# Quantized feed-forward kernel: hidden sums stored and loaded two pairs at a time, with the room of the first weights as two more places

## The chip, the cores and the metric

The kernel runs on one core of one Trainium2 chip. The metric is the device time of one execution in microseconds, lower is better. A core has a TensorE (PE, matmuls), a VectorE (DVE), a ScalarE (ACT), a GpSimd (POOL) and a SyncE (SP) that here only issues transfers. Each engine works through its own list of instructions in order and waits on semaphores; transfers run on 16 DMA engines that all queues share. The SP's transfers are queue q1 of the profile, ACT's are q10.

## The reference

`x` and `ctx` are 32 x 512 x 512 in fp32 (batch, time, features). Two layers are added to `x`, each fed with a layer norm of it. In short:

```python
def _L0_xattn_ref(q, k, v):            # called with q = layernorm(x), k = v = ctx
    kv = jnp.swapaxes(k * v, 0, 1)
    def step(r, kv_t):
        r = 0.9 * r + kv_t
        return (r, r)
    ...
    return q * jnp.swapaxes(rs, 0, 1)

def quant_linear(x, w, b):             # one scale for all of x, one per row of w
    xq, s_in = quant_act_uint8(x)      # s_in = max(x) / 255
    wq, s_w = quant_weight_int8_perchannel(w)
    bq = quant_bias_int32(b, s_in, s_w)
    return jnp.einsum('btd,fd->btf', xq, wq) + bq

x = x + _L0_xattn_ref(_layernorm(x), ctx, ctx)
h = jax.nn.relu(quant_linear(_layernorm(x), w1, b1))    # 2048 hidden features
x = x + quant_linear(h, w2, b2)
```

Both quantizations take one maximum over a whole tensor. So no hidden value can be quantized before the last hidden value is known: the sums of the first product have to be kept somewhere, and they are 32 x 2048 x 512 fp32 numbers, 134 MB.

## The kernel before

The work falls into three stages, and each waits for a maximum of the one before.

**Stage A** (scan and layer norms) reads `x` and `ctx`, scans with matmuls against small matrices of powers of 0.9, and stores the new `x` (`x2_scratch`, 1 MB a batch element). It also turns the weights into `w1T` and `w2T`.

**Stage B** (first product) goes over the 32 batch elements. For each, PE makes 16 hidden blocks of 128 features x 512 times, 4 matmuls each, two blocks at a time: such a *pair* is 128 partitions x 1024 fp32, 512 KB, in two PSUM banks (`hidden`, L893). There are three pairs of banks. ACT copies each pair into SBUF (`keep_sums`, L558), DVE takes its maximum (L746), and SP stores it to `hidden_scratch` (L374). Twelve places in SBUF take the pairs in turn (`hkeep`). A copy into a place waits until the pair that stood there is stored. The 16 pairs of the last two elements, the *held* ones, are not stored; they stay in 16 more places (`hheld`). So 240 pairs are stored.

**Stage C** (second product) takes the elements in *turns*, first the two held ones, then the 30 stored ones. SP loads the stored pairs back (L390) into a ring of all 28 places: the first 12 loads need only the finished stores, and each later one waits until ACT has scaled a pair that frees a place:

```python
hload = places            # 12 of hkeep, then 16 of hheld
NRING = len(hload)
...
if c >= NKEEP:
    sp.wait_ge(h_scaled, 2 * (c - NKEEP + 1))
```

ACT turns each block into quantized fp16 (`hq`, L613, 12 buffers), 16 blocks a turn, and PE runs 64 matmuls a turn on them (L935): for the first and the last four blocks (EDGE = 4) one output tile after the other, so that there four blocks are wanted within 16 matmuls, and in between block by block. DVE scales the result (L794) and adds it to `x2` (L811). ACT also issues, in each turn, the store of an output (L590) and the load of a later turn's `x2` (L594), 1 MB each; a load waits for the store of the same slot, which was issued 18 scalings earlier. These stand in ACT's list between the scalings. At the end four stores of 256 KB (L402) put out the last turn.

`w1T` (16 KB a partition) is read by stage B alone. In stage C nothing uses it.

Of the kernel before, what the change touches and what calls it, by code (L numbers as in the profile page):

```python
# [23 lines left out]
F32 = mybir.dt.float32  # L24
F16 = mybir.dt.float16

P = 128
# [14 lines left out]
HELD = 2  # L42
NXQ = 3
NKEEP = 12
# [17 lines left out]
def build(nc, x, ctx_in, w1, b1, w2, b2, out):  # L62
    NB, S, D = x.shape
# [3 lines left out]
    NF = F // P  # L67
    NU = NB * NI
    ROW = NI * D
    NP2 = NF // 2  # L70
# [6 lines left out]
    stored = list(range(NB - HELD))  # L77
    copied = stored + held
    turns_c = held + stored
    NLOAD = len(stored) * NP2  # L80
# [30 lines left out]
    w2_rows = w2.rearrange("(k p) f -> p k f", p=P)  # L111
    b1_rows = b1.rearrange("(c p) -> c p", p=P)
    b2_rows = b2.rearrange("(k p) -> k p", p=P)
    h_dram = nc.dram_tensor("hidden_scratch", [len(stored), NP2, P, 2 * S], F32, kind="Internal").ap()
    x2_dram = nc.dram_tensor("x2_scratch", [NB, P, ROW], F32, kind="Internal").ap()

    with ExitStack() as es:
        def sb(name, shape, dt=F32):
            return es.enter_context(nc.sbuf_tensor(name, shape, dt))

        def sem(name):
            return es.enter_context(nc.semaphore(name))
# [3 lines left out]
        arena = xq[:, :].bitcast(F32)  # L126

        w1T = sb("w1T", [P, KD, F], F16)
# [51 lines left out]

        PAIR = 2 * S
        o = NXQ * KD * S // 2
        places = [arena[:, at:at + PAIR] for at in range(o, o + 29 * PAIR, PAIR)] + [work[:, 3 * ROW + ROW // 2:4 * ROW]]
        places = [a.rearrange("p (n t) -> p n t", n=2) for a in places]
        xt = [arena[:, at:at + ROW].rearrange("p (i d) -> p i d", i=NI) for at in range(8 * ROW, 16 * ROW, ROW)] + x2t
# [3 lines left out]
        assert NKEEP + HELD * NP2 == len(places)  # L189
        hkeep = places[:NKEEP]  # L190
        hheld = places[NKEEP:]
        hload = places
        NRING = len(hload)
        hq = [xq[:, n * S:(n + 1) * S] for n in range(HQ)]
        g1 = [arena[:, n * D:(n + 1) * D] for n in range(NI)]
        ct = [arena[:, (1 + n) * ROW:(2 + n) * ROW].rearrange("p (i d) -> p i d", i=NI) for n in range(CS)]
# [43 lines left out]
        hid_ready = sem("hid_ready")  # L240
        kept_maxed = sem("kept_maxed")
        h_scales = sem("h_scales")
        h_scaled = sem("h_scaled")
# [2 lines left out]
        out_scales = sem("out_scales")  # L246
        hq_used = sem("hq_used")
        h_copied = sem("h_copied")
        h_stored = [sem(f"h_stored{n}") for n in range(NKEEP)]
        h_loaded = [sem(f"h_loaded{n}") for n in range(NRING)]  # L250
        x2c_loaded = [sem(f"x2c_loaded{n}") for n in range(XC)]
        bias_added = sem("bias_added")
# [15 lines left out]

        def stores_in(n):

            return len(range(n, NLOAD, NKEEP))

        def out_slot(s):

# [43 lines left out]
        @block.sync  # L318
        def _(sp):
            def load_x(j):  # L320
                if j == XS - 1:
                    sp.wait_ge(dve_step, 1)
                if j >= XS:
                    sp.wait_ge(stats2_in, j - XS + 1)
                    x2_is_stored(sp, j - XS)
                sp.dma_start(xt[j % XS], x_rows[j]).then_inc(x_loaded[j % XS], 16)

            def load_weights(m):
                w, k = quarters[m]
                wait_count(sp, w_int, m - 1)  # L330
                if w == 0:
                    sp.dma_start(w_stage[m % 2].rearrange("p (c d) -> p c d", c=4), w1_rows[:, 4 * k:4 * k + 4, :]).then_inc(w_loaded[m % 2], 16)
                else:
                    sp.dma_start(w_stage[m % 2], w2_rows[:, k, :]).then_inc(w_loaded[m % 2], 16)

            def store_x2(b):
                sp.wait_ge(x2_done, tile_at[(b, NI - 1)] + 1)
                sp.dma_start(x2_dram[b], xt[b % XS].rearrange("p i d -> p (i d)")).then_inc(x2_stored[b % XS], 16)

            def load_ctx(j):  # L340
                if j >= CS:
                    sp.wait_ge(scan_ready, scan_at[(j - CS, NI - 1)] + 1)
                sp.dma_start(ct[j % CS], ctx_rows[j]).then_inc(ctx_loaded[j % CS], 16)

            load_ctx(0)
            load_x(0)
            load_x(1)
            for j in range(1, CS):
                load_ctx(j)
                load_x(j + 1)  # L350
            load_weights(0)
            sp.dma_start(brow[:, :], b1_rows).then_inc(b_loaded, 16)
            sp.dma_start(brow2[:, :], b2_rows).then_inc(b_loaded, 16)
            load_x(CS + 1)
            for j in range(NB):
                if j > 0 and j - 1 not in late:
                    store_x2(j - 1)
                if j + LEAD < NB:
                    load_x(j + LEAD)
                for m in weights_at(j + 2):  # L360
                    if m > 0:
                        load_weights(m)
                if j + CS < NB:
                    load_ctx(j + CS)
            if NB - 1 not in late:
                store_x2(NB - 1)

            for n, b in enumerate(stored):
                if order_b[b] in late:
                    store_x2(order_b[b])  # L370
                for q in range(NP2):
                    c = copy_index(b, q)
                    sp.wait_ge(h_copied, c + 1)
                    sp.dma_start(h_dram[n, q], hkeep[c % NKEEP].rearrange("p n t -> p (n t)")).then_inc(h_stored[c % NKEEP], 16)  # L374


            def load_x2c(s):
                sp.wait_ge(x_scaled, (NB - 2) * NI)
                for b in parked:
                    x2_is_stored(sp, b)  # L380
                sp.dma_start(x2c[out_slot(s)].rearrange("p i d -> p (i d)"), x2_dram[order_b[turns_c[s]]]).then_inc(x2c_loaded[out_slot(s)], 16)

            for n in range(NKEEP):
                sp.wait_ge(h_stored[n], 16 * stores_in(n))
            sp.wait_ge(kept_maxed, NLOAD)

            def load_kept(c):
                if c >= NKEEP:
                    sp.wait_ge(h_scaled, 2 * (c - NKEEP + 1))
                sp.dma_start(hload[c % NRING].rearrange("p n t -> p (n t)"), h_dram[c // NP2, c % NP2]).then_inc(h_loaded[c % NRING], 16)  # L390

            for c in range(NKEEP):
                load_kept(c)
            for s in range(HELD, XC):
                load_x2c(s)
            for c in range(NKEEP, NLOAD):
                load_kept(c)

            last = len(turns_c) - 1
            for i in range(NI):  # L400
                sp.wait_ge(out_ready, last * NI + i + 1)
                sp.dma_start(out_rows[order_b[turns_c[last]], :, i, :], x2c[out_slot(last)][:, i, :]).then_inc(tail_stored, 16)  # L402
            sp.wait_ge(tail_stored, 16 * NI)
            for n in range(XC):
                sp.wait_ge(out_stored[n], 16 * len([m for m in range(last) if out_slot(m) == n]))
# [93 lines left out]
        def _(act):  # L499
# [45 lines left out]
            def keep_sums(b, q):  # L545
                c = copy_index(b, q)
                act.wait_ge(hid_ready, b * NP2 + q + 1)
                if b in held:
                    if c == NLOAD:
                        for done in parked:  # L550
                            x2_is_stored(act, done)
                    into = hheld[c - NLOAD]
                else:
                    if c >= NKEEP:
                        act.wait_ge(kept_maxed, c - NKEEP + 1)
                        act.wait_ge(h_stored[c % NKEEP], 16 * (c // NKEEP))
                    into = hkeep[c % NKEEP]
                act.activation(into, pair_banks(b, q), ACT.Copy).then_inc(h_copied, 1)  # L558

# [37 lines left out]
            for c in range(len(copied) * NF):  # L597
                q = c % NF
                pair = c // 2
                if c >= HQ:  # L600
                    before, place = divmod(c - HQ, NF)
                    if place == NF - 1:
                        act.wait_ge(acc_ready, (before + 1) * NI)
                    else:
                        act.wait_ge(hq_used, before * (NF - 1) + place + 1)
                if pair < HELD * NP2:
                    src = hheld[pair]
                else:
                    n = pair - HELD * NP2
                    if c % 2 == 0:  # L610
                        act.wait_ge(h_loaded[n % NRING], 16 * (n // NRING + 1))
                    src = hload[n % NRING]
                act.activation(hq[c % HQ], src[:, c % 2, :], ACT.Relu, bias=hb[:, q:q + 1], scale=hs[:, q:q + 1]).then_inc(h_scaled, 1)  # L613
                s, after = divmod(c - HQ - OUT_AT, NF)
                if after == 0 and 0 <= s < len(turns_c) - 1:
                    store_out(s)
                s, after = divmod(c - HQ - OUT_AT - XBACK, NF)
                if after == 0 and 0 <= s and s + XC < len(turns_c):
                    load_x2c(s + XC)
# [360 lines left out]
```

## Time and profile before

| | |
|---|---|
| median of 3 runs | 1235.2 us (1234.04 to 1237.2) |
| the profiled execution | 1235.45 us |
| its span in the profile | 1233.2 us |
| PE, ACT, DVE busy | 94%, 78%, 71% of the span |
| transfers | 448.76 MB, 364 GB/s over the span |

The span is what the profile shows between the first and the last instruction; 2.25 us of the profiled execution lie around it. PE's busy share is an average over three stages with different limits, so the stages have to be read one by one. The share of DMA can pass 100% a little, since packets of one engine overlap.

### The profile page before, as it was taken

The numbers are of one execution on the slowest core, as the hardware profiler recorded it, in microseconds if no ns is written. First come the engines' busy times: TensorE is split into PE (matmuls) and PEld (weight loads), VectorE is DVE, ScalarE is ACT, GpSimd is POOL, SyncE is SP. The second block draws the span as 40 slices with busy tenths as digits, with TensorE's granted clock in tenths as the row PEclk, the third lists the DMA queues.
The fourth block names the chain that finished last, engine by engine and source line by source line (L and its number), as shares of the span: only waits on it lengthen the run. The fifth ranks groups of instructions, "written<-read, shape, count | busy, mean of one in ns | idle before, by whom it ended". The sixth has DMA issues, their size and how long they took to land.

```text
span 1233.2 us, 15145 instructions
## 1 busy us (share of the span) xinstructions
PE 1155.7 (94%) x5194; PEld 526.5 (43%) x5194; DVE 872.4 (71%) x1273; ACT 955.9 (78%) x1195; POOL 156.1 (13%) x400
## 2 busy tenths in 40 slices
PE   5889788895999999999999998999999999999997
PEld 2334333332444444444444443344444444444443
DVE  6999999995777777777777777555655565556554
ACT  5888799894777777777777775888888788887775
POOL 4466555551000000000000000000000000000000
PEclk9888799997999999999999999899999999999999
DMA  9999999932777999999999977799999999999997
GB/s 389 419 419 400 408 382 387 420 116 106 321 290 286 383 420 374 362 359 358 351 355 354 361 318 289 266 385 417 416 415 415 418 417 412 416 415 415 416 417 291
DMA packets 98133, 448.76 MB, mean 364 GB/s; under 512 B 10740, under 2 KB 10760, under 8 KB 74760
## 3 DMA queue, kind: packets, MB, share of 16 engines
q1 hardware_dynamic: 86536, 363.90, 73.7%
q10 hardware_dynamic: 11520, 83.89, 18.4%
q8 instruction: 41, 0.67, 0.2%
q14 instruction: 36, 0.29, 0.1%
HBM read 254.81 MB, written 192.94 MB: 363 GB/s over the span
## 4 chain that ended last, share of the span: by engine, by line
PE 72%; DVE 10%; DMA 9%; ACT 5%; issue 3%; POOL 1%; ACTq 0%; SPq 0%; POOLq 0%; DVEq 0%
PE ps L893 36%; PE ps L935 30%; DMA xq<-hidden_scratch 5%; DMA xq<-in_ctx_dram 3%; DVE work L656 3%; DVE work L672 2%; PE ps L915 2%; PE ps L865 2%; ACT xq L513 2%; DVE xq L666 2%; PE ps L857 1%; DVE wmax L644 1%; ACT xq L502 1%; DVE work L666 1%; ACT xq L613 1%
## 5 line engine op out<-in xcount | busy, mean ns | idle before, releaser
L935 PE MATMUL ps<-w2T,xq 128*128 128x512 f16 x2048 | 447.1, 380 | 6.7 <-ACT xq L613 6.4
L893 PE MATMUL ps<-xq,w1T 128*128 128x512 f16 x2048 | 449.0, 380 | 1.4 <-DVE xq L755 1.4
L613 ACT ACTIVATE xq<-xq,hb,hs 128x512 f16<-128x512 f32 x494 | 356.6, 800 | 84.8 <-PE ps L935 53.6
L746 DVE TENSOR_REDUCE work<-xq 128x2 f32<-128x1024 f32 x255 | 311.0, 1220 | 126.2 <-ACT xq L558 126.2
L558 ACT ACTIVATE xq<-ps 128x1024 f32<-128x1024 f32 x255 | 260.9, 1023 | 123.6 <-PE ps L893 123.3
L935 PEld LDWEIGHTS ps<-w2T,xq 128*128 128x128 f16 x2048 | 200.3, 98 | 253.5 <-ACT xq L613 13.7
L893 PEld LDWEIGHTS ps<-xq,w1T 128*128 128x128 f16 x2048 | 199.4, 98 | 237.1 <-issue 2.4
L794 DVE TENSOR_TENSOR work<-ps,cs_bc 128x512 f32<-128x512 f32 x128 | 88.4, 691 | 189.3 <-PE ps L935 182.5
L857 PE MATMUL ps<-xq,work 128*128 128x512 f32 x256 | 143.2, 646 | 33.8 <-ACT xq L502 33.6
L865 PE MATMUL ps<-xq,work 128*128 128x512 f32 x192 | 109.1, 652 | 14.7 <-ACT xq L513 14.5
L513 ACT ACTIVATE xq<-ps,ones,cs_bc 128x512 f32<-128x512 f32 x128 | 98.8, 772 | 14.8 <-PE ps L865 13.2
L857 PEld LDWEIGHTS ps<-xq,work 128*128 128x128 f32 x256 | 50.0, 206 | 103.7 <-issue 64.3
L566 ACT ACTIVATE work<-work,qb,zrow 128x512 f16<-128x512 f32 x96 | 76.7, 805 | 9.8 <-DVE qb L737 9.1
L502 ACT ACTIVATE xq<-xq 128x2048 f32<-128x2048 f32 x32 | 61.1, 1908 | 21.3 <-DMA xq<-in_ctx_dram 21.3
L510 ACT ACTIVATE xq<-xq,nmean 128x512 f32<-128x512 f32 x96 | 68.7, 716 | 8.0 <-POOL cs_bc L464 8.0
L666 DVE CUSTOM_DVE_ANT_0 xq<-xq 128x512 f32<-128x512 f32 x96 | 67.6, 704 | 9.7 <-ACT xq L513 9.5
L865 PEld LDWEIGHTS ps<-xq,work 128*128 128x128 f32 x192 | 36.9, 204 | 75.4 <-ACT xq L513 45.4
L672 DVE BATCH_NORM_STATS2 work<-xq 128x6 f32<-128x512 f32 x96 | 65.8, 685 | 0.0
L805 DVE SCALAR_TENSOR_TENSOR work<-work,nmean,bq_bc 128x512 f32<-128x512 f32 x96 | 65.6, 744 | 0.0
L656 DVE BATCH_NORM_STATS2 work<-xq 128x6 f32<-128x512 f32 x96 | 63.6, 674 | 1.6 <-DMA xq<-in_x_dram 1.6
L811 DVE TENSOR_TENSOR work<-work 128x512 f32<-128x512 f32 x96 | 63.5, 682 | 0.0
L755 DVE COPY xq<-ps 128x2048 f16<-128x2048 f16 x32 | 38.9, 1215 | 1.2 <-PE ps L915 1.2
(109 smaller groups left out, 488.5 us busy)
## 6 DMA issues: line engine op xcount, KB each, us to landing
hidden_scratch<-xq SPq DMA_DIRECT2D x240, 512.0 KB, 6.2
xq<-hidden_scratch SPq DMA_DIRECT2D x232, 512.0 KB, 20.4
work<-x_scratch ACTq DMA_DIRECT2D x42, 1024.0 KB, 10.0
xq<-in_ctx_dram SPq DMA_DIRECT2D x32, 1024.0 KB, 9.2
xq<-in_x_dram SPq DMA_DIRECT2D x24, 1024.0 KB, 9.3
x_scratch<-xq SPq DMA_DIRECT2D x24, 1024.0 KB, 7.5
out_dram<-work ACTq DMA_DIRECT2D x24, 1024.0 KB, 8.0
xq<-in_L_ffn_w_dram SPq DMA_DIRECT2D x8, 1024.0 KB, 11.9
```

Source lines behind the costliest of these rows:

```text
L513: act.activation(g1[n % len(g1)], scan_bank(j), ACT.Identity, bias=ones[:, 0:1], scale=rstd1[:, u:u + 1]).then_inc(scan_scaled, 1)
L558: act.activation(into, pair_banks(b, q), ACT.Copy).then_inc(h_copied, 1)
L613: act.activation(hq[c % HQ], src[:, c % 2, :], ACT.Relu, bias=hb[:, q:q + 1], scale=hs[:, q:q + 1]).then_inc(h_scaled, 1)
L656: ins = dve.bn_stats(st1[:, j % RING * NI + i, :], xt[j % XS][:, i, :])
L666: dve.tensor_tensor_reduce(xi, g1[n % len(g1)], xi, 1.0, -3.0e38, ALU.mult, ALU.max, rowmax[:, j % RING * NI + i:j % RING * NI + i + 1]).t ...
L672: ins = dve.bn_stats(st2[:, j % RING * NI + i, :], xt[j % XS][:, i, :])
L746: dve.tensor_reduce(hmax[:, b * NF + 2 * q:b * NF + 2 * q + 2], src, AX.X, ALU.max).then_inc(kept_maxed, 1)
L794: dve.tensor_tensor(ot[:, i % 2, :], acc_bank(s, i), cs2_bc[:, :], ALU.mult).then_inc(acc_read, 1)
L857: last = pe.matmul(scan_bank(j), decay_mat[:, k * P:(k + 1) * P], ct[j % CS][:, k, :], start=(k == 0), stop=(k == NI - 1))
L865: pe.matmul(scan_bank(j), own_mat[:, (i - 1) * P:i * P], ct[j % CS][:, i, :], start=False, stop=True, skip_group_check=True).then_inc(scan ...
L893: last = pe.matmul(bank, w1T[:, k, f * P:(f + 1) * P], xq_rows(b, k), start=(k == 0), stop=(k == KD - 1))
L935: last = pe.matmul(acc_bank(s, i), src[:, i * P:(i + 1) * P], w2T[:, q, :], start=first, stop=final)
```

## The change

Two pairs become one unit, a *double* of 1 MB, 8 KB a partition.

- SP stores two pairs in one transfer once both are copied, into `hidden_scratch` of 30 x 4 doubles; the twelve places are six store buffers with six semaphores.
- The ring of stage C has 15 doubles: six of the store buffers, two in the room of `w1T`, and seven in the first 14 of the held places. The last two held places (one more of the arena and one in `work`) are not loaded into.
- Doubles 0 to 5 are loaded when all is stored, as before. Doubles 6 and 7 wait for the end of the first product (`hid_ready`), double 8 and on for `h_scaled`, four blocks at a time. ACT waits for a load at every fourth block, before at every second.

ACT, PE, DVE and POOL run the same computing instructions as before.

```diff
-    h_dram = nc.dram_tensor("hidden_scratch", [len(stored), NP2, P, 2 * S], F32, kind="Internal").ap()
+    h_dram = nc.dram_tensor("hidden_scratch", [len(stored), NP2 // 2, P, 4 * S], F32, kind="Internal").ap()
...
+        doubles = [arena[:, at:at + 2 * PAIR] for at in range(o, o + 26 * PAIR, 2 * PAIR)]
...
-        hload = places
-        NRING = len(hload)
+        NFIRST = NKEEP // 2
+        w1_room = w1T[:, :, :].rearrange("p k f -> p (k f)").bitcast(F32)
+        doubles[NFIRST:NFIRST] = [w1_room[:, at:at + 2 * PAIR] for at in range(0, 4 * PAIR, 2 * PAIR)]
+        NRING = len(doubles)
+        NFREE = NFIRST + 2
+        NTWO = NLOAD // 2
...
-                for q in range(NP2):
+                for q in range(0, NP2, 2):
                     c = copy_index(b, q)
-                    sp.wait_ge(h_copied, c + 1)
-                    sp.dma_start(h_dram[n, q], hkeep[c % NKEEP].rearrange("p n t -> p (n t)")).then_inc(h_stored[c % NKEEP], 16)
+                    sp.wait_ge(h_copied, c + 2)
+                    sp.dma_start(h_dram[n, q // 2], doubles[c // 2 % NFIRST]).then_inc(h_stored[c // 2 % NFIRST], 16)
...
-                if c >= NKEEP:
-                    sp.wait_ge(h_scaled, 2 * (c - NKEEP + 1))
-                sp.dma_start(hload[c % NRING].rearrange("p n t -> p (n t)"), h_dram[c // NP2, c % NP2]).then_inc(h_loaded[c % NRING], 16)
-
-            for c in range(NKEEP):
+                if NFIRST <= c < NFREE:
+                    sp.wait_ge(hid_ready, NB * NP2)
+                elif NFREE <= c < NRING:
+                    sp.wait_ge(h_scaled, 4 * (c - NFREE + 1))
+                elif c >= NRING:
+                    sp.wait_ge(h_scaled, HELD * NF + 4 * (c - NRING + 1))
+                sp.dma_start(doubles[c % NRING], h_dram[c // (NP2 // 2), c % (NP2 // 2)]).then_inc(h_loaded[c % NRING], 16)
+
+            for c in range(NFIRST):
                 load_kept(c)
             for s in range(HELD, XC):
                 load_x2c(s)
-            for c in range(NKEEP, NLOAD):
+            for c in range(NFIRST, NTWO):
                 load_kept(c)
...
-                        act.wait_ge(h_stored[c % NKEEP], 16 * (c // NKEEP))
+                        act.wait_ge(h_stored[c // 2 % NFIRST], 16 * (c // NKEEP))
...
-                    if c % 2 == 0:
-                        act.wait_ge(h_loaded[n % NRING], 16 * (n // NRING + 1))
-                    src = hload[n % NRING]
+                    two = n // 2 % NRING
+                    if c % 4 == 0:
+                        act.wait_ge(h_loaded[two], 16 * (n // 2 // NRING + 1))
+                    src = doubles[two].rearrange("p (n t) -> p n t", n=4)[:, n % 2 * 2:n % 2 * 2 + 2, :]
```

Where SP passes from the last stores to the loads, its list reads as follows before. L374 is the store of a pair, L390 the load of one, L381 the load of an `x2`; `x15` counts like rows, and what stands in brackets are the semaphores waited for. `xq` is the tensor in which 27 of the places lie, `work` has the last.

```order
109 L374 DMA hidden_scratch<-xq 128x1024 [waits h_copied] x160
...
111 L390 DMA xq<-hidden_scratch 128x1024 x11
...
114 L390 DMA xq<-hidden_scratch 128x1024 [waits h_scaled] x15
115 L390 DMA work<-hidden_scratch 128x1024 [waits h_scaled]
116 L390 DMA xq<-hidden_scratch 128x1024 [waits h_scaled] x27
```

And now (L379 is the store, L399 the load):

```order
109 L379 DMA hidden_scratch<-xq 128x2048 [waits h_copied] x80
...
111 L399 DMA xq<-hidden_scratch 128x2048 x5
...
114 L399 DMA w1T<-hidden_scratch 128x2048 [waits hid_ready] x2
115 L399 DMA xq<-hidden_scratch 128x2048 [waits h_scaled] x13
116 L399 DMA w1T<-hidden_scratch 128x2048 [waits h_scaled] x2
```

There are half as many transfers of twice the size, and two loads stand between the `x2` loads and the first that waits for a scaling.

ACT's copies of stage B, before (L558 the copy of a pair, L566 a quantization of `x`):

```order
441 L558 ACTIVATE xq<-ps 128x1024 [waits h_stored8,kept_maxed,hid_ready]
442 L558 ACTIVATE xq<-ps 128x1024 [waits h_stored9,kept_maxed,hid_ready]
443 L566 ACTIVATE work<-work,qb,zrow 128x512
444 L558 ACTIVATE xq<-ps 128x1024 [waits h_stored10,kept_maxed,hid_ready]
445 L558 ACTIVATE xq<-ps 128x1024 [waits h_stored11,kept_maxed,hid_ready]
```

And now:

```order
446 L567 ACTIVATE xq<-ps 128x1024 [waits h_stored0,kept_maxed,hid_ready] x2
447 L575 ACTIVATE work<-work,qb,zrow 128x512
448 L567 ACTIVATE xq<-ps 128x1024 [waits h_stored1,kept_maxed,hid_ready] x2
449 L575 ACTIVATE work<-work,qb,zrow 128x512
450 L567 ACTIVATE xq<-ps 128x1024 [waits h_stored2,kept_maxed,hid_ready] x2
```

The order is the same; two copies in a row wait for the store of one double, six doubles in turn.

## Rows read from the trace of the kernel before

**Rows 1.** The page: share of the span by engine on the chain that ended last.

```profile
PE 72%; DVE 10%; DMA 9%; ACT 5%; issue 3%; POOL 1%; ACTq 0%; SPq 0%; POOLq 0%; DVEq 0%
```

**Rows 2.** Busy time by stretch: PE, PEld, DVE, ACT, POOL, granted clock, DMA share, GB/s.

```profile
764.00:774.00 10.00, 3.44 (x15) 1.49 (x12) 7.58 (x20) 3.17 (x5) 0.00 (x0) 0.77 0.05 21
774.00:820.00 46.00, 45.71 (x195) 19.82 (x195) 24.09 (x48) 39.12 (x56) 0.00 (x0) 0.94 0.90 323
820.00:1149.00 329.00, 328.89 (x1524) 148.87 (x1522) 185.47 (x285) 269.92 (x375) 0.00 (x0) 1.00 1.02 416
1149.00:1222.00 73.00, 68.69 (x311) 30.13 (x312) 39.05 (x60) 57.41 (x81) 0.00 (x0) 1.00 0.98 398
```

**Rows 3.** Timeline of PE, stage C: start, duration, count, idle before and its releaser.

```profile
789.15 359.74 PE L935 MATMUL ps<-w2T,xq 128*128 128x512 f16 x1666
1149.17 0.39 PE L935 MATMUL ps<-w2T,xq 128*128 128x512 f16 x1 [0.28 <-ACT xq L613]
1149.88 13.77 PE L935 MATMUL ps<-w2T,xq 128*128 128x512 f16 x63 [0.31 <-ACT xq L613]
1164.61 0.39 PE L935 MATMUL ps<-w2T,xq 128*128 128x512 f16 x1 [0.96 <-ACT xq L613]
1165.32 13.77 PE L935 MATMUL ps<-w2T,xq 128*128 128x512 f16 x63 [0.31 <-ACT xq L613]
1179.44 0.39 PE L935 MATMUL ps<-w2T,xq 128*128 128x512 f16 x1 [0.35 <-ACT xq L613]
1180.14 13.77 PE L935 MATMUL ps<-w2T,xq 128*128 128x512 f16 x63 [0.32 <-ACT xq L613]
1194.54 0.39 PE L935 MATMUL ps<-w2T,xq 128*128 128x512 f16 x1 [0.62 <-ACT xq L613]
1195.24 13.77 PE L935 MATMUL ps<-w2T,xq 128*128 128x512 f16 x63 [0.32 <-ACT xq L613]
1209.64 0.39 PE L935 MATMUL ps<-w2T,xq 128*128 128x512 f16 x1 [0.63 <-ACT xq L613]
1210.35 16.79 PE L935 MATMUL ps<-w2T,xq 128*128 128x512 f16 x77 [0.32 <-ACT xq L613]
```

**Rows 4.** Timeline of ACT, the last two turns.

```profile
1208.77 1.52 ACT L613 ACTIVATE xq<-xq,hb,hs 128x512 f16<-128x512 f32 x2 [2.21 <-DMA xq<-hidden_scratch]
...
1221.93 0.81 ACT L613 ACTIVATE xq<-xq,hb,hs 128x512 f16<-128x512 f32 x1 [0.31 <-DMA xq<-hidden_scratch]
```

**Rows 5.** DMA queues and issues, 830 to 1130 us: packets, MB, share of 16 engines' time.

```profile
q1 hardware_dynamic: 21720, 79.10, 65.7%
q10 hardware_dynamic: 6234, 45.44, 36.2%
...
out_dram<-work ACTq DMA_DIRECT2D x15, 1024.0 KB, 8.0
```

**Rows 6.** DMA queues, stage A, 210 to 240 us.

```profile
DMA packets 1716, 12.51 MB, mean 417 GB/s; under 512 B 190, under 2 KB 190, under 8 KB 190
...
q1 hardware_dynamic: 1713, 12.48, 100.7%
```

**Rows 7.** DMA in stage A, 10 to 60 us.

```profile
DMA packets 3679, 20.93 MB, mean 419 GB/s; under 512 B 337, under 2 KB 357, under 8 KB 1381
```

**Rows 8.** Timeline of SP's issues, 735 to 800 us.

```profile
735.51 3.77 SPq L374 DMA_DIRECT2D hidden_scratch<-xq  x3
742.78 5.69 SPq L390 DMA_DIRECT2D xq<-hidden_scratch  x12
748.88 0.32 SPq L381 DMA_DIRECT2D work<-x_scratch  x1
749.60 0.32 SPq L381 DMA_DIRECT2D xq<-x_scratch  x1
774.43 23.05 SPq L390 DMA_DIRECT2D xq<-hidden_scratch  x15
```

**Rows 9.** The chain that ended last, stage B and the passage to stage C.

```profile
741.33 0.89 PE ps L915 x16
742.23 24.19 PE ps L893 x112
766.41 0.02 issue
766.43 1.03 ACT work L558
```

**Rows 10.** Stage B: the store's landing, then waits of 295 to 742 us.

```profile
L374 SPq DMA_DIRECT2D hidden_scratch<-xq x239: 319/320/827, 301.2 to 739.0; - x120
...
DMA to landing us min/median/max: 2.6/6.2/11.6
...
ACT xq L558 <- PE ps L893: 113.2, 152, 2.0
```

**Rows 11.** The chain, one element of stage B.

```profile
712.81 13.81 PE ps L893 x64
```

**Rows 12.** Timeline of DVE and SP at the end.

```profile
1224.59 0.69 DVE L794 TENSOR_TENSOR work<-ps,cs_bc 128x512 f32<-128x512 f32 x1 [5.62 <-PE ps L935]
...
1226.47 4.52 SPq L402 DMA_DIRECT2D out_dram<-xq  x4
```

More of the change, by code:

```diff
@@ L248, in build @@
         h_copied = sem("h_copied")
-        h_stored = [sem(f"h_stored{n}") for n in range(NKEEP)]
+        h_stored = [sem(f"h_stored{n}") for n in range(NFIRST)]
         h_loaded = [sem(f"h_loaded{n}") for n in range(NRING)]
@@ L269, in stores_in @@
         def stores_in(n):
-            return len(range(n, NLOAD, NKEEP))
+            return len(range(n, NTWO, NFIRST))
         def out_slot(s):
@@ L381, in load_x2c @@
                 sp.dma_start(x2c[out_slot(s)].rearrange("p i d -> p (i d)"), x2_dram[order_b[turns_c[s]]]).then_inc(x2c_loaded[out_slot(s)], 16)
-            for n in range(NKEEP):
+            for n in range(NFIRST):
                 sp.wait_ge(h_stored[n], 16 * stores_in(n))
```

## The prediction, made before the changed kernel was run

> **What bounds the kernel now.** I read the chain of waits first, for who holds the end, then the busy time by stretch, for where that changes, then the timeline of PE, for the idle time itself. The chain is PE for 72% and DMA for 9% [rows 1]. In stage B it is an unbroken run of PE: 13.81 us of matmuls and 0.89 us of transposes an element, 14.70 us [rows 9, 11]. ACT, which copies the sums, waits there for PE, 113.2 us in all, never for a store [rows 10]. So stage B has nothing to give by its transfers.
>
> Stage C is different. PE is full from 820 to 1149 us, but the DMA engines are too, at a share of 1.02 and 416 GB/s [rows 2]. A turn moves 8 pairs of 0.524 MB and two transfers of 1.049 MB, 6.29 MB: at 416 GB/s 15.1 us. PE needs 64 matmuls of 0.2158 us (13.77 us less the last one's 0.39, over 62 steps [rows 3]), 13.8 us. DMA is 1.3 us a turn too slow, and lives off what it is ahead. That is used up at 1149 us. From there on PE's long runs start at 1149.88 and 1210.35 us, four turns apart, 15.1 us each, the DMA's pace [rows 3]. PE's idle time before its ten rows is 0.28 + 0.31 + 0.96 + 0.31 + 0.35 + 0.32 + 0.62 + 0.32 + 0.63 + 0.32 = 4.4 us. From 789 to 1149 us it has none: 1665 steps of 0.2158 and a last 0.39 are 359.7 of 359.74 us. **So all that faster or earlier loads can give is 4.4 us**, unless something outside stage C moves.
>
> **Part 1, packets of 8 KB for 4 KB.** From 830 to 1130 us q1 (the loads of pairs, 4 KB a partition) took 65.7% of 16 x 300 us, 3154 us, for 79.10 MB: 39.87 us a MB. q10 (8 KB) took 36.2%, 1738 us, for 45.44 MB: 38.24 us a MB [rows 5]. If q1 came down to q10's price, it would take 3025 us, 129 engine-us less, that is 8.05 us of 306 (300 at a share of 1.02), 2.6%. Over the 400 us of full DMA from 820 us to the last landing at 1221.9 us [rows 2, 4] that is 10.5 us. The other bound is the rate in sum. Stage A, with nearly all its bytes in 8 KB rows, had 417 and 419 GB/s [rows 6, 7] where stage C has 416: 0.7% at best, 2.9 us, and 1.0 us by the 417. In rows 6 a MB cost 38.7 us, which lies between (16 x 30 x 1.007 / 12.48), 1.8% of the total, 7.4 us. I take 7 us, since price by engine time is the closer match (same stage, same reads), and keep 1.0 and 10.5.
>
> The Trainium skill (DMA: Bandwidth & Descriptors, "Why small descriptors are slow (HBM only)") tells of a fixed overhead of about 3 cycles a packet beside one cycle for 32 bytes. As an estimate from that page, 131 cycles twice against 259 make 1.2% of q1's time, some 3 us in place of my 7; the rows show more, but both are enough.
>
> **Part 2, two more places and an earlier start.** Before, 12 loads and two `x2` loads are issued from 742.78 us, and nothing from then to 774.43 us, when the first scalings free a place [rows 8]; the share of DMA is 0.05 from 764 to 774 us [rows 2]. Now doubles 6 and 7 (2.1 MB, 5 us at 416 GB/s) are issued at the end of the first product, 766.4 us [rows 9], into this idle time. But two held places are no longer loaded into. So stored pair n (even) waited for 2n - 22 scalings, and its neighbour for 2n - 20; now both wait for 2n - 24 (the wait of double c is 32 + 4(c - 14) with c = n/2). The loads are ahead by 1 to 2 pairs, at 1.26 us of DMA each 1.3 to 2.5 us; I take 1.9. It is a gain in the stream, since DMA is full from 820 us on.
>
> **Part 3, what doubles cost.** The first pair of a double now waits for its neighbour, and ACT has four blocks to scale where it had two, at 0.75 us each (1.52 us for two [rows 4]). Where PE stalls it wants blocks 14 and 15 of a turn: before, one pair landed at 1208.77 us and gave both in 1.5 us; now it takes 3.0 us. Cost 1.5 us, only where DMA is behind. The first pair of a double is wanted earlier than its neighbour by two blocks, 1.7 us at PE's pace, about what the neighbour takes to come. That is the same effect, so it isn't counted twice. Half the issues (0.32 us each on SP [rows 8]) cost nothing either way, since SP only waits.
>
> **Part 4, six store buffers.** A copy may start when the double stored 12 pairs ago has landed. That store now goes out after its second pair. From there to the copy are 11 pairs of 1.838 us less 1.0 us of copy: 19.2 us, where a store of 512 KB landed in 6.2 us, 11.6 at most [rows 10]. With three pairs of banks PE is hurt 2.6 us later (two pairs of work, 3.7, less the copy of 1.0), so at a landing of 21.8 us. 1 MB moves in 2.5 us against 1.26, so I expect 8 to 13 us, hidden behind PE. The last store lands some 1.3 us later, and so the first loads start nearer 744 us. These have until 772.9 us and more, as stage C begins with held pairs: nothing.
>
> **Part 5, sharing with q10.** The bigger packets of q1 give it a bigger part where both queues have work, so outputs and `x2` may take 10 to 11 us in place of 8.0 [rows 5]. The `x2` load waits on ACT for a store issued 18 scalings, 15.5 us, before. Hidden, by 4.5 us.
>
> **The sum.** DMA is ahead at the end by 7 + 1.9 - 1.5 = 7.4 us more than now, between 0.8 (1.0 + 1.3 - 1.5) and 11.5 (10.5 + 2.5 - 1.5). PE can use 4.4 of it; then it is full from 789 us to its last matmul. The tail behind it (DVE from 1224.59 us, four steps, the stores from 1226.47 us [rows 12]) moves along unchanged. Span 1233.2 - 4.4 = 1228.8 us, execution 1235.45 - 4.4 = 1231.05 us. The profiled execution is 0.25 us above the median of the runs, so 1230.8 us, -0.36%. A measurement here tells some 0.3% (3.7 us) from no change.
>
> **Rivals.**
> - *The loads gain, but less than the stalls.* The summed rates are right (417 to 419 against 416), not the engine time: gain 0.8 to 3.3 us, 1231.9 to 1234.4 us, some stalls stay before 1210 us. For it: the rates themselves. Against: stage A's rows hold weights in shorter rows as well, and reads for another pattern. 18%.
> - *Bytes alone set the rate.* If memory gives 416 GB/s whatever the packets, part 1 is zero, and parts 2 and 3 leave -0.2 to 1.0 us: 1234.2 to 1235.4 us, no change. For it: 416, 417 and 419 GB/s are near each other; against: the unequal price of q1 and q10 in the same stretch. 12%. The Trainium skill (same page, "Where 436 GB/s comes from") has a limit of memory per core of about 358 GB/s, by which size would not matter; this trace's 416 GB/s is above it.
> - *Slower, by the six store buffers.* If a 1 MB store that meets an `x2` load takes twice the 11.6 us, 23.2 us, each such meeting costs PE 23.2 - 21.8 = 1.4 us. It decides from 21.8 us on: once in an element (30 times) it adds 42 us, in a third of them 14 us, 1245 us. Against it: 11.6 us was the longest of 239. 8%.
> - Other losses over 0.3%: 3%.
> - *Stalls gone*, my forecast, own range 1229.8 to 1231.9 us: 59%.
>
> **Numbers.** Faster by over 0.3% is below 1231.5 us: 59% of the forecast, nearly all of its range, and little of the first rival: 0.58. Within 0.3%: 0.31. Slower: 0.11. Range: 1229.5 us (forecast less a scatter of 0.1%) to 1235.0 us, which takes in the first rival and most of the second.
>
> **What would show it.** Right: PE without idle rows between 789 us and its last matmul, near 1222.7 us; ACT's waits for loads, which hold it back now by 2.21 us in a turn [rows 4], rare after 1149 us; q1 near 38.2 to 38.7 us a MB; loads into `w1T` near 766 us; stage B still 14.70 us an element. Wrong: q1 still at 39.9; idle time of PE before blocks 12 to 15 of late turns (loads still behind); ACT's copies waiting for stores (six buffers too few); a store's landing above 19 us. My forecast falls if the loads, not PE, still set the last turns, or if stage B or the passage at 766 to 776 us grows.

## The result and the profile after

| | before | changed |
|---|---|---|
| median of 6 runs | 1235.15 us (1234.04 to 1237.2) | 1229.88 us (1229.07 to 1231.06) |
| profiled execution, its span | 1235.45, 1233.2 us | 1231.06, 1228.8 us |

The ratio is 0.9952, with a 95% interval of 0.9943 to 0.9962. The change is faster by 5.3 us by the medians, 4.7 to 7.0 us by the interval. A ratio is taken over all runs of both kernels, so here and below it isn't exactly that of the two medians.

The chain of the changed kernel no longer holds a load of the hidden sums; PE has 78% of it where it had 72% [rows 1].

```profile
PE 78%; DVE 10%; DMA 5%; ACT 4%; issue 2%; POOL 1%; SPq 0%; POOLq 0%; DVEq 0%; ACTq 0%
```

PE's timeline from the start of its long run in stage C to its last matmul is now one row, where [rows 3] had eleven (start, duration, count):

```profile
790.95 431.83 PE L945 MATMUL ps<-w2T,xq 128*128 128x512 f16 x2000
```

It is the same 2000 matmuls, the last 2000 of stage C's 2048. Before, they went from 789.15 to 1210.35 + 16.79 = 1227.14 us, 437.99 us. So stage C is 6.16 us shorter.

The same stretches as in [rows 2] (PE, PEld, DVE, ACT, POOL, granted clock, DMA share, GB/s):

```profile
764.00:774.00 10.00, 4.65 (x20) 2.07 (x18) 7.29 (x14) 3.07 (x3) 0.00 (x0) 0.88 0.82 329
774.00:820.00 46.00, 44.49 (x187) 19.29 (x188) 23.77 (x53) 40.02 (x56) 0.00 (x0) 0.92 0.78 292
820.00:1149.00 329.00, 329.00 (x1526) 149.12 (x1524) 187.14 (x288) 273.62 (x381) 0.00 (x0) 1.00 1.01 422
1149.00:1222.00 73.00, 73.00 (x340) 33.08 (x339) 40.37 (x63) 54.48 (x76) 0.00 (x0) 1.00 0.90 376
```

The idle DMA time from 764 to 774 us is filled (0.82 for 0.05). The full stretch runs at 422 GB/s for 416. From 774 to 820 us the DMA engines idle more than before (0.78 for 0.90), so of the 3.1 MB that were moved more in the first of these stretches, 1.4 MB are lost in the second: by 820 us the changed kernel is some 1.7 MB ahead. After 1149 us PE has no idle time, and the DMA engines have some.

The queues from 830 to 1130 us, as in [rows 5]:

```profile
q1 hardware_dynamic: 11142, 81.14, 64.8%
q10 hardware_dynamic: 6234, 45.44, 36.1%
...
work<-x_scratch ACTq DMA_DIRECT2D x17, 1024.0 KB, 13.4
out_dram<-work ACTq DMA_DIRECT2D x16, 1024.0 KB, 9.0
```

Half the packets carry the bytes of q1, at 16 x 300 x 0.648 / 81.14 = 38.33 us a MB for 39.87. The stores of outputs land in 9.0 us for 8.0.

SP's issues at the passage, as in [rows 8]:

```profile
745.67 2.98 SPq L399 DMA_DIRECT2D xq<-hidden_scratch  x6
749.08 0.32 SPq L386 DMA_DIRECT2D work<-x_scratch  x1
749.80 0.32 SPq L386 DMA_DIRECT2D xq<-x_scratch  x1
767.89 0.79 SPq L399 DMA_DIRECT2D w1T<-hidden_scratch  x2
777.30 19.93 SPq L399 DMA_DIRECT2D xq<-hidden_scratch  x7
```

The two loads into `w1T` go out at the end of the first product. The stores of stage B land in 3.8 to 10.7 us:

```profile
DMA to landing us min/median/max: 3.8/6.8/10.7
```

Stage C is 6.16 us shorter, but the profiled executions differ by 4.39 us. The other 1.8 us lie ahead, where the change alters nothing: stage B began 0.79 us later, its first 16 matmuls took 0.67 us longer, and the first 45 of stage C 0.33 us. The chain of before, then of after:

```profile
294.74 5.39 PE ps L893 x16
...
775.87 11.73 PE ps L935 x45
```

```profile
295.53 6.06 PE ps L903 x16
...
777.33 12.06 PE ps L945 x45
```

Both places follow a pause of PE, and the granted clock is below full speed there: 0.58 before and 0.50 after from 290 to 300 us, 0.84 and 0.78 from 774 to 792 us. Of the two levels, 2.4 and 1.2 GHz, 0.50 is the lower one throughout, and the others are mixtures. The moment at which the clock rises again differs from run to run. In another kernel below (loads alone, same stage A), the 16 matmuls took 5.05 us. Whole times scatter by 2 us and more (1234.04 to 1237.2 us before), while the length of PE's run of 2000 matmuls can be compared to some tenths: in the four kernels below without a stall of PE it is 431.83 us each time. I use both.

### The profile page after: what moved, and what is told of

Read it like the earlier page. It is cut to its first block, busy times and chain, and to the rows that moved or that the text cites. A ratio compares the mean times of both kernels' runs of the same rounds, so it can differ in the third digit from the quotient of the medians.

```text
span 1228.8 us, 14782 instructions
## 1 busy us (share of the span) xinstructions
PE 1156.1 (94%) x5194; PEld 527.5 (43%) x5194; DVE 872.8 (71%) x1273; ACT 955.2 (78%) x1195; POOL 156.3 (13%) x400
## 4 chain that ended last, share of the span: by engine, by line
PE 78%; DVE 10%; DMA 5%; ACT 4%; issue 2%; POOL 1%; SPq 0%; POOLq 0%; DVEq 0%; ACTq 0%
PE ps L903 36%; PE ps L945 36%; DMA xq<-in_ctx_dram 4%; DVE work L666 3%; DVE work L682 2%; PE ps L925 2%; PE ps L875 2%; DVE xq L676 2%; ACT xq L522 1%; PE ps L867 1%; DVE wmax L654 1%; DVE work L676 1%; ACT xq L511 1%; DMA xq<-in_x_dram 1%; ACT xq L519 0%
## 5 line engine op out<-in xcount | busy, mean ns | idle before, releaser
L623 ACT ACTIVATE xq<-xq,hb,hs 128x512 f16<-128x512 f32 x446 | 321.0, 800 | 68.5 <-PE ps L945 59.4
L623 ACT ACTIVATE xq<-w1T,hb,hs 128x512 f16<-128x512 f32 x64 | 46.5, 800 | 9.8 <-PE ps L945 9.3
```

## The experiments

Each was built from the changed kernel or from the one before, and is compared with the kernel before on the same chip. "The 2000" is the time from the start of PE's long run in stage C to its last matmul: 437.99 us before, 431.83 us changed.

### What the stalls are worth: half of each load left out

The kernel before, which loads back only the first half of each pair (the second block is scaled from what stood there, so the output is another one):

```diff
-sp.dma_start(hload[c % NRING].rearrange("p n t -> p (n t)"), h_dram[c // NP2, c % NP2])
+sp.dma_start(hload[c % NRING].rearrange("p n t -> p (n t)")[:, 0:S], h_dram[c // NP2, c % NP2][:, 0:S])
```

> The kernel before, with only the first 2 KB of each partition's 4 KB loaded back: the second block of each pair is scaled from what stood in its place, so the output is another. No load can be late. It measures what all stalls of PE for late loads are worth in the kernel before. Idle rows and restarts (each break costs the last matmul's 0.38 us in place of a step of 0.216): 6.2 us, 2000 matmuls in 431.8 us, 1229 to 1230 us. Idle rows alone: 4.4 us, 433.6 us for the 2000, 1231 us.

Measured: 0.9956 (0.9943 to 0.9968), 1230.98 us beside 1235.65. PE's timeline:

```profile
791.22 431.83 PE L935 MATMUL ps<-w2T,xq 128*128 128x512 f16 x2000
```

With no load late, the 2000 take exactly what they take in the changed kernel. The stalls of before were worth 6.16 us, and the change took all of them. The rows' idle times (4.42 us) are not the whole. In a stream the next matmul starts 0.216 us after the one before it; at a break that one shows its full 0.39 us first. That is 0.174 us more at each of the ten breaks, 1.74 us in all, and 4.42 + 1.74 = 6.16.

### Longer rows without the extra places, and fewer places still

```diff
-        doubles[NFIRST:NFIRST] = [w1_room[:, at:at + 2 * PAIR] for at in range(0, 4 * PAIR, 2 * PAIR)]
...
-        NFREE = NFIRST + 2
+        NFREE = NFIRST
```

> The change without the room of the first weights: 13 doubles in the ring, no load at the end of the first product, packets of 8 KB as in the change. Theory (the gain is cheaper bytes, and what counts is how far the loads are ahead): against the kernel before, the ring holds 2 to 3 pairs less, 2.5 to 3.8 us of DMA, doubles cost 1.5 us, cheaper packets give 7 to 10 us over 400 us (38.3 against 39.9 us a MB). Net 2 to 6 us ahead, where all stalls of PE before are worth 6.2 us (4.4 us idle and ten restarts of 0.17 us): 1229.5 to 1233 us, with a few idle gaps of PE in the last turns. Rival (the two extra places and the earlier start are what helped): slower than before by 2.5 to 5 us, 1237.5 to 1240 us.

Measured: 0.9963 (0.995 to 0.9977), 1231.66 us beside 1236.44. PE's timeline shows one row:

```profile
793.34 432.13 PE L944 MATMUL ps<-w2T,xq 128*128 128x512 f16 x2000
```

A ring of 26 pairs, smaller than before, with longer rows takes 5.9 of the 6.2 us: at the upper end of what I expected, and not the rival. The 0.3 us that are left fit one break too short to part the row: from 1149 to 1222 us PE is busy for 72.87 of 73 us, so 0.13 us of idle time and a restart of 0.17.

With `doubles = doubles[:11]` in place of the first removed line:

> The change with a ring of 11 doubles only (22 pairs; before 28, with 13 doubles 26), so that its lead is measured where it no longer covers all. Theory (every pair in the ring is 1.26 us of DMA at the end, every us of lead one us less of stalls, until none is left): the split test gave 2.2 us for ring, start and grain of the change; eight pairs less are 10.1 us; the packets give 2.5% of 400 us, 9.9 us. Net 2 us of the 6.2: 2000 matmuls of stage C in 436 us where before took 438.0 and the change 431.8, 1233 to 1234.5 us. If the packets gave nothing: 8 us slower than before. If they alone decide and the ring doesn't matter: as the change.

Measured: 0.9989 (0.998 to 0.9999), 1235.3 us beside 1235.65, the 2000 in 437.51 us (787.00 to 1224.51). The stalls are back. PE's timeline, late turns:

```profile
1166.67 13.81 PE L945 MATMUL ps<-w2T,xq 128*128 128x512 f16 x63 [0.32 <-ACT xq L623]
1180.80 0.39 PE L945 MATMUL ps<-w2T,xq 128*128 128x512 f16 x1 [0.32 <-ACT xq L623]
...
1211.17 13.34 PE L945 MATMUL ps<-w2T,xq 128*128 128x512 f16 x61 [0.32 <-ACT xq L623]
```

Three turns from 1166.67 to 1211.17 us are 14.83 us each, where before they were 15.12. This is the DMA's pace with rows of 8 KB, measured where DMA sets it: 1.9% better, 7.7 us over the 26.5 turns of full DMA. Four pairs less in the ring cost 437.51 - 432.13 = 5.4 us, 1.35 us a pair. The gain over before is 0.5 us, where I expected 2. The breaks have moved too: before, the last one stood 77 matmuls before the end, at block 15 of a turn; here it stands 61 before the end, at block 3 of the last turn, which lies in the same double as blocks 0 to 2.

### The ring alone, pair by pair

The kernel before with four more places in the room of `w1T` (32 pairs, rows of 4 KB):

```diff
-        hload = places
+        hload = hkeep + [w1_room[:, at:at + PAIR].rearrange("p (n t) -> p n t", n=2) for at in range(0, 4 * PAIR, PAIR)] + hheld
...
+                if NKEEP <= c < NKEEP + 4:
+                    sp.wait_ge(hid_ready, NB * NP2)
+                elif c >= NKEEP + 4:
+                    sp.wait_ge(h_scaled, 2 * (c - NKEEP - 4 + 1))
```

> The kernel before, pair by pair in rows of 4 KB, with the room of the first weights as four more places: a ring of 32 pairs, four of them loaded at the end of the first product. Theory (a lead of DMA time is a lead at the end, up to the 6.2 us of stalls): four pairs of 1.26 us, 5.0 us, none lost to doubles: 1229.5 to 1231.5 us, at an unchanged 39.9 us a MB, a gap or two of PE left in the last turns. Rival (only cheaper bytes help, since the DMA engines are full anyway): 1235 us.

Measured: 0.9958 (0.9945 to 0.9972), 1231.72 us beside 1236.44. PE's timeline and the queue from 830 to 1130 us:

```profile
790.48 415.21 PE L938 MATMUL ps<-w2T,xq 128*128 128x512 f16 x1923
1205.86 16.79 PE L938 MATMUL ps<-w2T,xq 128*128 128x512 f16 x77 [0.16 <-ACT xq L616]
```

```profile
q1 hardware_dynamic: 21570, 78.53, 65.2%
```

One break of 0.16 us is left, the 2000 take 432.17 us, and a MB still costs 39.85 us. So four more pairs of lead in the ring do the same as cheaper bytes, and either is nearly enough by itself.

### The change in rows of 4 KB

The same ring, start and grain as the change, once as two transfers of 512 KB, once as one of 1 MB whose two pairs lie apart in memory. The edits show the loads; stores, the layout in memory and the counts of the semaphores follow them:

```diff
-sp.dma_start(doubles[c % NRING], h_dram[c // (NP2 // 2), c % (NP2 // 2)]).then_inc(h_loaded[c % NRING], 16)
+for h in range(2):
+    sp.dma_start(doubles[c % NRING][:, h * PAIR:(h + 1) * PAIR], h_dram[2 * c // NP2, 2 * c % NP2 + h]).then_inc(h_loaded[c % NRING], 16)
```

> The change with the same ring of 15 doubles, the same waits and the same bytes, but each double stored and loaded by two transfers of 512 KB in rows of 4 KB. Theory (cheaper packets): q1 back at 39.9 us a MB, 416 GB/s, stalls of PE from 1150 us on as before; only 1.9 - 1.5 = 0.4 us of lead is left: 1233.5 to 1236 us. Rival (the ring and the earlier start): as fast as the change, 1230 us. Second rival (bytes alone set the rate): also 1230 us, and q1 at 38.3 us a MB.

```diff
-    h_dram = nc.dram_tensor("hidden_scratch", [len(stored), NP2 // 2, P, 4 * S], F32, kind="Internal").ap()
+    h_dram = nc.dram_tensor("hidden_scratch", [len(stored), NP2 // 2, 2, P, 2 * S], F32, kind="Internal").ap()
...
+sp.dma_start(doubles[c % NRING].rearrange("p (h t) -> p h t", h=2), h_dram[c // (NP2 // 2), c % (NP2 // 2)].rearrange("h p t -> p h t"))
```

> The change, with each double moved by one transfer of 1 MB as there, but in rows of 4 KB (the two pairs of a double lie apart in memory). It parts the length of a row from the number of transfers. If the row's length is the cause: q1 at 39.9 us a MB, the 2000 matmuls of stage C in 435.8 us as with two transfers of 4 KB rows, 1232.5 to 1234.5 us. If the number of transfers is: q1 at 38.3 us a MB, 431.8 us, as fast as the change.

Measured: two transfers 0.9975 (0.9964 to 0.9986), 1233.41 us, the 2000 in 435.78 us (791.16 to 1226.94); one transfer 0.9982 (0.9971 to 0.9993), 1233.95 us, the 2000 in 436.27 us (790.33 to 1226.60). The queue of the one with 1 MB transfers, 830 to 1130 us, shows the old price, 16 x 300 x 0.655 / 78.91 = 39.84 us a MB:

```profile
q1 hardware_dynamic: 20471, 78.91, 65.5%
```

With half the transfers and the old rows nothing is gained by fewer transfers. The length of a row is what makes a byte cheaper. Ring, early start and grain of the change together are worth 1.7 to 2.2 us, where I had put 0.4.

The stretches of [rows 2] before the DMA engines are full, with two transfers:

```profile
764.00:774.00 10.00, 5.29 (x23) 2.34 (x21) 6.97 (x11) 3.45 (x4) 0.00 (x0) 0.87 0.80 315
774.00:820.00 46.00, 43.85 (x186) 19.07 (x187) 24.10 (x56) 40.01 (x56) 0.00 (x0) 0.92 0.80 298
```

Against 21 and 323 GB/s before, that is 1.8 MB more by 820 us, 4.3 us of DMA at 416 GB/s. With one transfer it was 314 and 295 GB/s, 1.6 MB and 3.9 us.

### Transfers of 512 KB in rows of 8 KB

```diff
+for h in (slice(0, P // 2), slice(P // 2, P)):
+    sp.dma_start(doubles[c % NRING][h, :], h_dram[c // (NP2 // 2), c % (NP2 // 2)][h, :]).then_inc(h_loaded[c % NRING], 16)
```

> The change with each double stored and loaded by two transfers of 64 partitions, 512 KB each, in rows of 8 KB. It parts the length of a row from the size of a transfer. If the row's length is the cause: as the change, 1229 to 1231 us, q1 near 38.4 us a MB, no idle gap of PE in stage C after 792 us. If it is the number of transfers (fewer and larger ones): like e2_rows_of_4KB, 1233.5 to 1236 us, q1 near 39.9 us a MB.

Measured: 1418.52 us (1386.37 to 1435.13) beside 1236.44; its two shortest runs alone give 1.129 (1.1225 to 1.1353). The run told nothing of the question, since something else broke in. From 830 to 1130 us:

```profile
DMA packets 13234, 90.06 MB, mean 300 GB/s; under 512 B 2250, under 2 KB 2250, under 8 KB 2250
...
q1 hardware_dynamic: 8753, 57.33, 67.5%
q10 hardware_dynamic: 4467, 32.54, 33.7%
```

The engines are full, at 300 GB/s. A MB of q1 costs 56.5 us, and one of q10, whose transfers were not changed and go to all 128 partitions, 49.7 us for 38.2. The second try took the even and the odd partitions (`doubles[...][h::2, :]`, and the same rows in memory):

> The change with each double stored and loaded by two transfers of 64 partitions, the even and the odd ones, in rows of 8 KB. The halves (0 to 63, 64 to 127) took 1418 us with the engines full at 300 GB/s, so that run told nothing on row and transfer size. If it was slow because 64 neighbouring partitions are written at a time: here 423 GB/s and q1 near 38.3 us a MB, 2000 matmuls of stage C in 432 us, 1229 to 1231 us, and then rows of 8 KB in transfers of 512 KB are enough. If any transfer of 64 partitions is slow: as there, 1350 us and more.

Measured: 0.9953 (0.9937 to 0.997), 1230.4 us, the 2000 in 431.83 us:

```profile
DMA packets 18603, 126.69 MB, mean 422 GB/s; under 512 B 3151, under 2 KB 3151, under 8 KB 3151
...
q1 hardware_dynamic: 12316, 80.73, 64.6%
```

38.4 us a MB: transfers of 512 KB are as good as those of 1 MB, if the rows are 8 KB and the 64 partitions of a transfer are every second one. Nor do the small packets matter: there are 3151 under 512 B here at 38.4 us a MB, and 1895 in the kernel with 1 MB transfers in 4 KB rows at 39.84.

### Stores alone, loads alone

The kernel before with the stores of the change (a load then reads one half of each 8 KB row):

```diff
-                    sp.wait_ge(h_copied, c + 1)
+                    sp.wait_ge(h_copied, c + 2)
+                    sp.dma_start(h_dram[n, q // 2], doubles[c // 2 % NFIRST]).then_inc(h_stored[c // 2 % NFIRST], 16)
...
+sp.dma_start(hload[c % NRING]..., h_dram[c // NP2, c % NP2 // 2][:, c % 2 * PAIR:(c % 2 + 1) * PAIR])
```

> The kernel before with the stores of the change alone (1 MB, rows of 8 KB, six buffers); the loads stay pairs of 4 KB rows in a ring of 28. Theory (stage B waits for PE alone, only the loads count): no difference, stalls of stage C as before, the 2000 matmuls in 438 us, within 0.15% of before. Rival (the stores give or take time, by fewer store waits or by six buffers): a difference of 2 us or more.

The changed kernel with the stores of before (pairs, twelve buffers):

> The change with its loads and its ring of 15 doubles, but the stores of the kernel before: pairs of 512 KB, rows of 4 KB, twelve buffers. Theory (only the loads count): as the change, 2000 matmuls of stage C in 432 us, 0.4 to 0.6% faster than before. Rival (part of the gain is in the stores): 433 us and more, or a slower stage B.

Measured: stores alone 1.0011 (0.9998 to 1.0024), 1237.86 us beside 1235.65, the 2000 in 438.58 us; loads alone 0.9941 (0.9924 to 0.9958), 1229.38 us beside 1235.7, the 2000 in 431.83 us. Stores alone are not told from no change, and the 2000 are 0.6 us longer with them, not shorter. PE is full through stage B in both. The whole gain is in the loads.

### The change again

> The change itself once more, beside the other two and on their chip. PE without a gap in stage C: 2000 matmuls in 431.8 us, 6.2 us less than before; 0.995 of before. If the 5.3 us of the first comparison were the true size and not 6.2: 0.9957, no difference that this tells for sure; 0.9964 (the 4.4 us of the prediction) would be the upper end.

Measured, with no edit: 0.9949 (0.9936 to 0.9963), 1230.01 us beside 1235.7, the 2000 in 431.83 us once more. 0.9964 is just outside this interval too. No kernel here is faster than the change beyond its interval: with PE full from its first long run in stage C to its last matmul, the loads of the hidden sums have nothing more to give.

## Why the prediction came out as it did

**Where DMA binds, and where not: right.** Stage B took no part, the late loads of stage C were what held PE, and the likeliest case (stalls gone) is what happened. 1229.88 us lies in the forecast's own range, 1229.8 to 1231.9 us, at its lower end.

**"All that faster or earlier loads can give is 4.4 us": mis-sized, and so was the sum.** The term measured 6.16 us. It added up the idle times of the ten rows and left out that each break also costs a restart of 0.17 us, since a matmul takes 0.39 us in these rows and only its overlap with the next makes the step 0.216. The rows had it: 437.99 us for 2000 matmuls at 0.2158. The forecast of -0.36%, a ratio of 0.9964, lies just outside the measured interval, 0.9943 to 0.9962; 6.16 us for 4.4 would have made it 0.995. The run with half loads shows the 6.16 us directly.

**Part 1, cheaper bytes (7 us, bounds 1.0 and 10.5): right by its size.** q1 came to 38.33 us a MB, nearly q10's 38.24, which would give 10 us. But the share of DMA fell from 1.02 to 1.01 in [rows 2]'s stretch: packets overlap less. The rate rose by 1.4 to 1.7% (422 for 416, 423 in the narrower stretch), and the pace of a turn by 1.9%: 6 to 8 us. Neither the price by engine time nor stage A's rates gave the size; the 7 us lay between them and was a choice. The first rival, a rate of 417 to 419 GB/s with stalls left over, did not come about. Of the rivals, "bytes alone" is refuted by the queue rows, and by 4 KB rows in the same ring costing 4.0 to 4.4 us more than 8 KB ones.

**Parts 2 and 3, ring, early start, grain (1.9 - 1.5 = 0.4 us): too low.** They measured 1.7 to 2.2 us together. A pair in the ring is worth 1.35 us, near the 1.26 I had. What I had wrong was the wait: 32 + 4(c - 14) scalings for double c holds from double 15 on. Doubles 8 to 14 wait for 4(c - 7) in the code, which is 2n - 28 and not 2n - 24, so their pairs go out 3 to 4 pairs ahead of before, and that is before 820 us, where the DMA engines still have idle time. The two kernels with 4 KB rows agree: by 820 us they were 3.9 to 4.3 us of DMA ahead of before, where I took 1.9. By this, doubles would cost some 2 us (4.3 less 2.2, 3.9 less 1.7) and not 1.5. That is an estimate, as no run parts grain from lead. The sizes of the ring don't add up to better than 1.5 us: by 7.7, 2.2 and four pairs less (5.4), the kernel without `w1T`'s room should have had 1.7 us of stalls left, and had 0.3.

**Part 4, six store buffers: right.** Longest landing 10.7 us (expected 8 to 13), far from the 21.8 at which it would hurt. The rival that ended slower did not come about. The first loads went out at 745.67 us, 1.4 us later after taking off the 1.46 us that the whole passage had slipped.

**Part 5, sharing: hidden, as said, but misread.** I took 8.0 us for outputs and `x2` alike, and it is the outputs' landing. `x2` had this row before:

```profile
work<-x_scratch ACTq DMA_DIRECT2D x17, 1024.0 KB, 11.2
```

So outputs went from 8.0 to 9.0 us and `x2` from 11.2 to 13.4, where I said 10 to 11 for both.

The DMA's gain (6 to 8 us and 1.7 to 2.2) is larger than the stalls, so a gain capped by what PE can use was the right form, and the errors in parts 2, 3 and 5 did not reach the time. The size of the cap did.

## What to carry to other kernels

When an engine is full but for some breaks, take the cost of the breaks from the length of the whole run against count times step, not from the sum of idle rows. When two engines are both full, find which one lives off a lead and when that is used up; the gain is capped by the stalls after that moment, and a longer ring and cheaper bytes draw on the same cap. Rows of 8 KB instead of 4 KB were worth 1.4 to 1.9% of the DMA's time here, where its engines are full (422 GB/s for 416, turns of 14.83 us for 15.12), with transfers of 512 KB as with those of 1 MB.

## What the hardware showed unexpectedly

A transfer to 64 neighbouring partitions is slow even in 8 KB rows with all engines busy: 56.5 us a MB, against 38.4 for 64 partitions taken as even or odd and 38.3 for all 128. Loads suffer most; in stage B, from 430 to 740 us, q1 with the stores of halves took 41.4 us a MB (75.2% of 16 x 310 us for 90.11 MB) against 38.0 in the changed kernel (70.4% for 91.80 MB). The Trainium skill (SBUF — State Buffer, "Door 1: The DMA port swizzle") says that bandwidth depends on how many of 16 ports the partitions reach, and that partitions 0 to 63 reach 8 of them, 64 to 127 the other 8. By its rule for the port of a partition, the even partitions reach all 16, and so do the odd ones. Then halves should be slow, and even and odd partitions not. The two runs agree in this, 56.5 against 38.4 us a MB, though the slowdown of the loads is 1.47 times and not double. That the ports are the cause is not shown by them.
